# Post-norm attention and routed experts on one core: row maxima 24 steps ahead of the exponentials, shared-bank work and GpSimd splits in another order

## The chip, the core and the metric

The kernel runs on one core of a Trainium2 chip. The metric is the device time of one execution in microseconds (us); lower is better. Engines are named as in the profile: PE (TensorE matmul) with PEld (its weight loads), DVE (VectorE), ACT (ScalarE), POOL (GpSimd) and SP (SyncE, which here only issues DMAs).

## What is computed

Sixteen sequences of 512 rows and 128 columns go through attention with 16 heads of rank 8, a layer norm over the sum with the input, eight experts of which each row takes two, and a second layer norm.

```python
zq, zk, zv = q @ V, k @ V, v @ V
att = einsum('bhqr,bhkr->bhqk', zq, zk) / sqrt(rank)
att = softmax(att, axis=-1)
y_r = einsum('bhqk,bhkr->bhqr', att, zv)
...
x = layernorm(x + attention(x))
topk_scores, topk_idx = top_k(softmax(x @ gate_w.T), 2)
...
h = relu(einsum('td,ehd->teh', xf, w1) + b1)
expert_out = einsum('teh,edh->ted', h, w2) + b2
x = layernorm(x + combine(expert_out))
```

## The kernel before

The kernel has an attention stage, which also routes the rows to their experts, and after it an expert stage and a last norm, which the change leaves alone. The attention stage is a software pipeline over the 16 batches, written out: every engine runs `body(b)` for b from -2 to 17, and each body walks 32 steps s (eight pairs of heads by four blocks of 128 rows). Inside `body(b)` the flags `cur`, `nxt`, `proj`, `prev` and `prev2` say whether batch b, b+1, b+2, b-1 and b-2 exist, and so which work is there.

In each step PE makes two pairs of matmuls into a ring of three PSUM banks, `score_ps`. `scores(s)` (L578) is the transposed scores of batch b, from which ACT makes the exponentials (L687, `probs`). `maxima(s)` (L594) is the scores of batch b+1, from which DVE takes row maxima (L853, `row_max`, called a reduction below). So maxima run 32 steps, a whole batch, ahead of exponentials. Half a batch of maxima (16 steps) is transposed on PE (`max_transpose`, L540), negated on DVE (`neg`, L700), split in three bf16 parts on POOL (`split_max`, four instructions of L388 to L394) and written by six one-row DMAs of SP into `q_stack` (`max_rows`, L944), so that the score matmul subtracts the maximum itself. `scores(0)` waits for the first half's rows, `scores(16)` for the second half's. Every second step PE adds `av` (L556), probabilities by values.

One further bank, `misc_ps`, is shared by everything else. At each odd step PE may put one thing there (`misc(s)`: x transposed, the q, k and v projections, y transposed, the output projection, ranks, logits), and ACT or DVE empties it one step later. On DVE the even steps hold these and the small routing work: `choose(n, k)`, k from 0 to 20, picks the two experts of every row in pairs of instructions placed just ahead of a step's reduction, and `route` (from s = 18) makes row addresses. On POOL stand in one order per body: `split_max(b, 1)`, `x_bo`, `split_q` (four instructions of `q_parts`, as soon as ACT has copied `q_f`, L664), the norm's `rstd`, `split_k`, `split_max(b+1, 0)`, and eight indirect DMAs that scatter rows (`routed_d`, L923). SP issues the loads of `x_in`, `k_stack` and `q_stack` (L956), the stores of the parts (L951) and `max_rows`, also in a fixed order. In body(-1), where maxima run without exponentials, PE also transposes the expert weights from step 16 on (L607), once both loads of them have landed (L985 and L986).

All waits are semaphores, so each engine's order is what is written. The waits that matter are these: `scores(s)` waits for the reduction two steps before (the bank it takes over), `maxima(s)` for the exponential one step before, and at a batch's first step `scores(0)` waits for the last reduction of all, since the ring restarts with bank 0.

Of the kernel before, what the change touches and what calls it, by code (L numbers as in the profile page):

```python
# [5 lines left out]
B, T, D = 16, 512, 128  # L6
# [11 lines left out]
HALF = STEPS  # L18
POS = 8
# [52 lines left out]
def build_layer(nc, x, wq, bq, wk, bk, wv, bv, wo, bo, u, v, gate_w, w1, b1, w2, b2, out):  # L72
# [19 lines left out]
    with top:  # L92
# [30 lines left out]
        with att:  # L123
# [289 lines left out]

            with nc.Block() as block:  # L414
                @block.tensor
                def _(pe):
                    def body(b, cur, nxt, proj, prev, prev2):
                        n1, n2, p1, p2 = b + 1, b + 2, b + -1, b + -2

                        def misc(s):  # L420

                            if s == 1 and cur:
                                wait(pe, S["red_done"], b.count(STEPS, STEPS))
                                if prev:
                                    wait(pe, S["yn_sb"], p1.count(HG, 3))
                                else:
                                    wait(pe, S["negmax_sb"], b.count(2, 1))
                                max_transpose(1)
                            if s == 3 and prev:
                                if cur:  # L430
                                    wait(pe, S["negmax_sb"], b.count(2, 2))
                                else:
                                    wait(pe, S["yn_sb"], p1.count(HG, 3))
                                y_transpose(p1, 3)
                            if s == 5 and proj:
                                pe.wait_ge(x_loaded[n2.parity], n2.count_parity(16, 16))
                                if prev:
                                    wait(pe, S["yn_sb"], p1.count(HG, 4))
                                elif cur:
                                    wait(pe, S["negmax_sb"], b.count(2, 2))  # L440
                                else:
                                    wait(pe, S["k_sb"], n1.count(1, 1))
                                for t in range(QT):
                                    last = nc.tensor.transpose(misc_ps[:, t * P:(t + 1) * P], x_in[n2.parity][:, t, :], ident[:, :])
                                last.then_inc(S["xt_done"], 1)
                            if s == 7 and prev:
                                if proj:
                                    wait(pe, S["xt_sb"], n2.count(1, 1))
                                wait(pe, S["yn_sb"], p1.count(HG, 4))
# [3 lines left out]
                            if s == 9 and proj:  # L453
                                pe.wait_ge(S["xt_sb"], n2.count(1, 1))
                                if prev:
                                    wait(pe, S["ynt_sb"], p1.count(1, 1))
                                nc.tensor.matmul(misc_ps[:, :], wq_t[:, :], x_t[n2.parity][:, :], start=True, stop=True).then_inc(S["q_done"], 1)
                            if s == 11 and prev:
                                pe.wait_ge(S["ynt_sb"], p1.count(1, 1))
                                if proj:  # L460
                                    wait(pe, S["q_sb"], n2.count(1, 1))
# [3 lines left out]
                            if s == 13 and cur:  # L465
                                if prev:
                                    wait(pe, S["res_ready"], p1.count(1, 1))
                                else:
                                    wait(pe, S["q_sb"], n2.count(1, 1))
                                y_transpose(b, 0)  # L470
                            if s == 15 and proj:
                                wait(pe, S["q_sb"], n2.count(1, 1))
                                if cur:
                                    wait(pe, S["yn_sb"], b.count(HG, 1))
                                nc.tensor.matmul(misc_ps[:, :], wk_t[:, :], x_t[n2.parity][:, :], start=True, stop=True).then_inc(S["k_done"], 1)
                            if s == 17 and prev2:
                                if proj:
                                    wait(pe, S["k_sb"], n2.count(1, 1))
                                elif cur:
                                    wait(pe, S["yn_sb"], b.count(HG, 1))  # L480
                                elif prev:
                                    wait(pe, S["res_ready"], p1.count(1, 1))
                                else:
                                    wait(pe, S["logits_sb"], p2.count(1, 1))
# [9 lines left out]
                            if s == 19 and nxt:  # L494
                                if prev2:
                                    wait(pe, S["slot_step"], p2.count(8, 2))
                                elif proj:
                                    wait(pe, S["k_sb"], n2.count(1, 1))
                                wait(pe, S["xt_sb"], n1.count(1, 1))
# [3 lines left out]
                            if s == 21 and cur:  # L503
                                if nxt:
                                    wait(pe, S["v_sb"], n1.count(1, 1))
                                else:
                                    wait(pe, S["slot_step"], p2.count(8, 2))
                                y_transpose(b, 1)
                            if s == 23 and nxt:
                                pe.wait_ge(S["red_done"], n1.count(STEPS, STEPS // 2))  # L510
                                if cur:
                                    wait(pe, S["yn_sb"], b.count(HG, 2))
                                else:
                                    wait(pe, S["v_sb"], n1.count(1, 1))
                                max_transpose(0)
                            if s == 25 and prev:
                                if nxt:
                                    wait(pe, S["negmax_sb"], n1.count(2, 1))
                                elif cur:
                                    wait(pe, S["yn_sb"], b.count(HG, 2))  # L520
                                else:
                                    wait(pe, S["slot_step"], p2.count(8, 2))
                                pe.wait_ge(S["x1_ready"], p1.count(QT, QT))
                                for t in range(QT):
                                    last = nc.tensor.transpose(misc_ps[:, t * P:(t + 1) * P], rows[p1.parity][0][:, t, 0:D], ident[:, :])
                                last.then_inc(S["x1t_done"], 1)
                            if s == 27 and prev:
                                pe.wait_ge(S["x1t_sb"], p1.count(1, 1))
                                for t in range(QT):
                                    last = nc.tensor.matmul(misc_ps[:, t * E:(t + 1) * E], x1_t[:, t * P:(t + 1) * P], gate_t[:, :], start=True, stop=True)  # L530
                                last.then_inc(S["logits_done"], 1)
                            if s == 29 and cur:
                                if prev:
                                    wait(pe, S["logits_sb"], p1.count(1, 1))
                                else:
                                    wait(pe, S["negmax_sb"], n1.count(2, 1))
                                y_transpose(b, 2)
# [23 lines left out]
                        def scores(s):  # L561
                            c = 2 * (s // GROUP) + s % 2
                            kb = s % GROUP // 2
                            if s == 0:
                                wait(pe, S["red_done"], b.count(STEPS, STEPS))
                            elif s == 1:
                                wait(pe, S["exp_done"], b.count(STEPS, 0))
                            elif nxt:
                                wait(pe, S["red_done"], n1.count(STEPS, s - 1))
                            elif s == 2:  # L570
                                wait(pe, S["red_done"], b.count(STEPS, STEPS - 1))
                            else:
                                wait(pe, S["exp_done"], b.count(STEPS, s - 2))
                            if s % (STEPS // 2) == 0:
                                pe.wait_ge(maxrow_loaded[s // (STEPS // 2)], b.count(MAX_LOADS, MAX_LOADS))
                            for a in range(2):
                                at = slice(a * ROWS, (a + 1) * ROWS)
                                last = nc.tensor.matmul(score_ps[2 * s % 3][:, a, :], k_stack[b.parity][at, c, kb * P:(kb + 1) * P],  # L578
# [3 lines left out]
                        def maxima(s):  # L582
                            c, g = divmod(s, QT)
                            if s % GROUP == 0:
                                pe.wait_ge(stack_loaded[s // GROUP], n1.count(LOADS, LOADS))
                            if not cur:
                                wait(pe, S["red_done"], n1.count(STEPS, s - 1))
                            elif s == 0:
                                wait(pe, S["red_done"], b.count(STEPS, STEPS if not prev else STEPS - 1))
                            else:  # L590
                                wait(pe, S["exp_done"], b.count(STEPS, s))
                            for a in range(2):
                                at = slice(a * ROWS, (a + 1) * ROWS)
                                last = nc.tensor.matmul(score_ps[(2 * s + 1) % 3 if cur else s % 2][:, a, :], q_stack[n1.parity][at, c, g * P:(g + 1) * P],  # L594
                                                        k_stack[n1.parity][at, c, :], start=True, stop=True, tile_position=(a * ROWS, 0))
# [15 lines left out]
                        for s in range(STEPS):  # L611
                            if cur:
                                scores(s)
                            if nxt:
# [665 lines left out]
```

## Time and profile before

| | us |
|---|---|
| three runs | 1219.59, 1218.85, 1216.17 (median 1218.85) |
| the profiled execution, its own time | 1213.83 |
| its span, first to last instruction | 1212.0 |
| DVE busy in the span | 1013.8 |
| PE busy in the span | 1036.8 |
| ACT busy in the span | 894.0 |
| POOL busy in the span | 582.7 |

The attention stage fills the span up to about 864 us, a short run-out follows, and the expert stage begins at about 903 us. Busy shares over the whole span mix these stages; what the change is worth has to be read in one batch of the attention stage, from reduction to reduction on DVE.

### The profile page before, as it was taken

How to read it: one execution, taken by the hardware profiler on the slowest of the kernel's cores; microseconds unless marked ns; L12 is line 12 of the kernel's file. 1: busy time of each engine (PE TensorE's matmuls, PEld its weight loads, DVE VectorE, ACT ScalarE, POOL GpSimd, SP SyncE). 2: the span in 40 equal slices, each digit the busy share in tenths (PEclk: the TensorE clock that was granted, in tenths of full speed). 3: DMA queues.
4: the chain of work that ended last, by engine and by line, in shares of the span. 5: the costliest groups of instructions: out<-in, count | busy, mean ns of one | idle time of the engine just before them, and what ended most of it. 6: DMA issues, size and time to landing. Idle time of an engine off the chain costs nothing. (4 is left out here: it accounts for less than half of the span.)

```text
span 1212.0 us, 24700 instructions
## 1 busy us (share of the span) xinstructions
PE 1036.8 (86%) x7709; PEld 507.6 (42%) x7709; DVE 1013.8 (84%) x2339; ACT 894.0 (74%) x1113; POOL 582.7 (48%) x780
## 2 busy tenths in 40 slices
PE   3379889899898998999989989897629999999967
PEld 2032222222232322222222223232219999999952
DVE  1588899999999999999999999994258888888845
ACT  1047778787787777887778778778529999999927
POOL 2133224444444545345444554422356777777745
PEclk9999999999999999999999999999959999999989
DMA  2842232423424244232342342300022222222246
GB/s 66 269 147 56 89 101 71 129 54 112 125 71 118 58 126 134 54 107 78 107 133 53 107 121 77 113 8 22 21 67 71 68 69 70 69 70 69 67 170 257
DMA packets 108790, 114.31 MB, mean 94 GB/s; under 512 B 19816, under 2 KB 82066, under 8 KB 108704
## 3 DMA queue, kind: packets, MB, share of 16 engines
q1 hardware_dynamic: 99104, 92.10, 26.4%
q0 software_dynamic: 8448, 16.93, 4.0%
q10 hardware_dynamic: 1152, 4.19, 0.9%
q8 instruction: 47, 0.77, 0.3%
q14 instruction: 39, 0.32, 0.1%
HBM read 64.45 MB, written 48.44 MB: 93 GB/s over the span
## 5 line engine op out<-in xcount | busy, mean ns | idle before, releaser
L853 DVE TENSOR_REDUCE row_max<-score_ps 128x2 f32<-128x1024 f32 x512 | 614.2, 1217 | 48.9 <-PE score_ps L594 44.4
L687 ACT ACTIVATE probs<-score_ps 128x1024 f32<-128x1024 f32 x512 | 519.3, 1024 | 140.6 <-PE score_ps L578 131.4
L556 PE MATMUL av_ps<-probs,v_one 128*9 128x512 f32 x2048 | 268.8, 597 | 9.2 <-ACT probs L687 9.2
L578 PE MATMUL score_ps<-q_stack,k_stack 64*128 64x512 bf16 x1024 | 199.2, 387 | 51.6 <-DVE row_max L853 47.3
L594 PE MATMUL score_ps<-k_stack,q_stack 64*128 64x512 bf16 x1024 | 200.1, 388 | 44.9 <-ACT probs L687 20.2
L1140 ACT ACTIVATE w_cur<-experts 128x1156 f32 x136 | 158.5, 1167 | 41.0 <-PEq L414 20.8
L578 PEld LDWEIGHTS score_ps<-q_stack,k_stack 64*128 64x128 bf16 x1024 | 48.6, 92 | 333.8 <-DVE row_max L853 187.0
L1236 POOL DMA_INDIRECT y_d<-y_out,place x136 | 137.1, 1008 | 43.5 <-issue 43.5
L923 POOL DMA_INDIRECT routed_d<-rows,slot_i x128 | 124.6, 974 | 47.0 <-issue 38.6
L1097 PE MATMUL up_ps<-xt_sb,w_cur 128*128 128x128 f32 x1088 | 145.6, 277 | 0.0
L1105 PE MATMUL down_ps<-w_cur,hidden_r 128*128 128x128 f32 x1088 | 143.4, 275 | 0.0
L1097 PEld LDWEIGHTS up_ps<-xt_sb,w_cur 128*128 128x128 f32 x1088 | 134.2, 194 | 0.0
L1105 PEld LDWEIGHTS down_ps<-w_cur,hidden_r 128*128 128x128 f32 x1088 | 132.3, 192 | 0.0
L388 POOL TENSOR_TENSOR max_parts<-neg_max,zeros 32x128 bf16<-32x128 f32 x32 | 14.3, 447 | 200.5 <-DVE neg_max L700 200.5
L388 POOL TENSOR_TENSOR q_parts<-q_f,zeros 128x512 bf16<-128x512 f32 x15 | 19.1, 1276 | 174.2 <-ACT q_f L664 174.2
L1194 DVE TENSOR_TENSOR hidden<-up_ps,w_cur 128x512 f32<-128x512 f32 x136 | 93.6, 688 | 2.7 <-PE up_ps L1097 2.7
L594 PEld LDWEIGHTS score_ps<-k_stack,q_stack 64*128 64x128 bf16 x1024 | 51.0, 94 | 93.5 <-ACT probs L687 48.0
L1148 ACT ACTIVATE hidden_r<-hidden 128x512 f32<-128x512 f32 x136 | 85.4, 628 | 5.8 <-DVE hidden L1194 5.0
L1231 POOL TENSOR_TENSOR half_x<-x_rows_sb,halves 128x128 f32<-128x128 f32 x136 | 53.5, 394 | 35.4 <-DVE y_out L1182 26.8
L556 PEld LDWEIGHTS av_ps<-probs,v_one 128*9 128x9 f32 x2048 | 30.5, 88 | 90.5 <-issue 80.2
L1178 DVE TENSOR_TENSOR y_bias<-down_ps,w_cur 128x128 f32<-128x128 f32 x136 | 39.8, 293 | 27.9 <-PE down_ps L1105 27.0
L1088 PE MATMUL xt_ps<-ident,x_rows_sb 128*128 128x128 f32 x136 | 37.8, 278 | 18.9 <-DMA x_rows_sb<-routed_d 18.9
(191 smaller groups left out, 1177.3 us busy)
## 6 DMA issues: line engine op xcount, KB each, us to landing
k_stack<-k_stack_d SPq DMA_DIRECT2D x64, 256.0 KB, 5.6
q_stack<-q_stack_d SPq DMA_DIRECT2D x64, 256.0 KB, 6.6
x_rows_sb<-routed_d SPq DMA_DIRECT2D x136, 65.0 KB
q_stack_d<-q_parts SPq DMA_DIRECT2D x32, 192.0 KB, 2.8
k_stack_d<-k_parts SPq DMA_DIRECT2D x32, 192.0 KB, 2.8
x_in<-L_attn_x SPq DMA_DIRECT2D x16, 256.0 KB, 6.5
q_stack_d<-q_parts SPq DMA_DIRECT2D x32, 128.0 KB, 2.5
k_stack_d<-k_parts SPq DMA_DIRECT2D x32, 128.0 KB, 2.6
```

What stands on the lines that cost most here:

```text
L556: last = nc.tensor.matmul(av_ps[32 * g:32 * g + V_COLS, :], v_one[n.parity][:, kb, HG * hg + g, :], probs[:, (2 * j + g // 2) % P_RING, g ...
L578: last = nc.tensor.matmul(score_ps[2 * s % 3][:, a, :], k_stack[b.parity][at, c, kb * P:(kb + 1) * P], q_stack[b.parity][at, c, :], start= ...
L594: last = nc.tensor.matmul(score_ps[(2 * s + 1) % 3 if cur else s % 2][:, a, :], q_stack[n1.parity][at, c, g * P:(g + 1) * P], k_stack[n1.p ...
L687: nc.scalar.activation(probs[:, s % P_RING, :, :], score_ps[2 * s % 3][:, :, :], ACT.Exp).then_inc(S["exp_done"], 1)
L853: nc.vector.tensor_reduce(row_max[:, s // (STEPS // 2), :, s % (STEPS // 2)], score_ps[(2 * s + 1) % 3 if cur else s % 2][:, :, :], AX.X, ...
L923: nc.gpsimd.indirect_dma_start(routed_d, bass.IndirectOffsetOnAxis(ap=slot_i[p2.parity][:, w, t:t + 1], axis=0), rows[p2.parity][w][:, t, ...
L1097: last = nc.tensor.matmul(up_ps[u % 4][:, h * P:(h + 1) * P], w_cur[u][:, h * P:(h + 1) * P], xt_sb[u % 2][:, :], start=True, stop=True)
L1105: last = nc.tensor.matmul(down_ps[u % 2][:, :], hidden_r[u % 4][:, h, :], w_cur[u][:, HID + h * D:HID + (h + 1) * D], start=(h == 0), stop ...
L1140: nc.scalar.activation(w_cur[u][:, :], experts[:, bass.ds(e, 1), :].rearrange("p a h -> p (a h)"), ACT.Copy).then_inc(M["w_copied"], 1)
L1148: nc.scalar.activation(hidden_r[u % 4][:, :, :], hidden[u % 4][:, :, :], ACT.Relu).then_inc(M["relu_out"], 1)
L1194: nc.vector.tensor_tensor(hidden[u % 4][:, :, :], up_ps[u % 4][:, :].rearrange("p (h t) -> p h t", t=P), w_cur[u][:, B1].unsqueeze(2).to_b ...
L1236: nc.gpsimd.indirect_dma_start(y_d, bass.IndirectOffsetOnAxis(ap=place[u][:, :], axis=0), y_out[u][:, :], None, bounds_check=2 * B * T - 1 ...
```

## The change

A constant `LAG = 24` takes the place of the whole-batch lead. The reduction that belongs to step s of body b is now number 32b + s + 24 counted over all batches, so a body works on the last eight maxima of its own batch in steps 0 to 7 and on the first 24 of the next batch after that. Body(-1) starts its maxima at step 8, and body(15) has maxima in its first eight steps. The ring of `score_ps` banks runs on over the batches (`exp_bank`, `max_bank`), and `scores(0)` waits, as any step does, for the reduction two steps before.

With this the work that depends on maxima moves: the second half's `max_transpose` from step 1 to 9 and `neg` from 2 to 10, the first half's from 23 and 24 to 25 and 26. Transposing x moves from step 5 to 1 and q from 9 to 5; x1 transposed goes from 25 to 27 and the logits from 27 to 31. `choose` 0 and 1 now stand at step 0 of the next body and 2 to 20 at its steps 3 to 12, in place of steps 28 and 31 and 0 to 8. On POOL `split_q` comes ahead of `split_max(b, 1)`, and `split_max(b+1, 0)` stands behind the third scatter, not ahead of the first. On SP the stores of the q parts come ahead of the second half's rows, and the next stacks ahead of the first half's rows.

```diff
+LAG = 24
...
+            def maximum_at(b, s):
+                m = b.c * STEPS + s + LAG
+                return m if 0 <= m < B * STEPS else None
+
+            def exp_bank(b, s):
+                return score_ps[2 * (b.c * STEPS + s) % 3]
+
+            def max_bank(b, s):
+                return score_ps[s % 2] if b.c < 0 else score_ps[(2 * (b.c * STEPS + s) + 1) % 3]
...
+                        def emptied(s):
+
+                            order = ((1, proj, "xt_sb", n2, 1, 1), (3, prev, "yn_sb", p1, HG, 4), (5, proj, "q_sb", n2, 1, 1),
...
-                            if s == 0:
-                                wait(pe, S["red_done"], b.count(STEPS, STEPS))
-                            elif s == 1:
-                                wait(pe, S["exp_done"], b.count(STEPS, 0))
-                            elif nxt:
-                                wait(pe, S["red_done"], n1.count(STEPS, s - 1))
...
+                            at_step = b.c * STEPS + s
+                            if at_step == 0:
+                                pe.wait_ge(S["red_done"], LAG)
+                            elif at_step > 1 and at_step - 2 + LAG < B * STEPS:
+                                pe.wait_ge(S["red_done"], at_step - 1 + LAG)
+                            elif at_step > 1:
+                                pe.wait_ge(S["exp_done"], at_step - 2)
...
-                            if s == 6 and proj:
+                            if s == 2 and proj:
                                 act.wait_ge(S["xt_done"], n2.count(1, 1))
...
-                            if s == 10 and proj:
+                            if s == 6 and proj:
                                 act.wait_ge(S["q_done"], n2.count(1, 1))
...
-                            if s == 30 and prev:
-                                act.wait_ge(S["logits_sb"], p1.count(1, 1))
+                            if s == 2 and prev2:
+                                act.wait_ge(S["logits_sb"], p2.count(1, 1))
...
-                            if s == 2 and cur:
+                            if s == 10 and cur:
                                 neg(b, 1)
-                            if s <= 8 and prev2:
-                                for k in (2 * s + 4, 2 * s + 5):
+                            if s == 0 and prev2:
+                                choose(p2, 0)
+                                choose(p2, 1)
+                            if 3 <= s <= 12 and prev2:
+                                if s == 3:
+                                    dve.wait_ge(S["exps_sb"], p2.count(1, 1))
+                                for k in (2 * s - 4, 2 * s - 3):
...
-                        if cur:
-                            split_max(b, 1)
                         if prev:
                             pool.wait_ge(xres_loaded[p1.parity], p1.count_parity(16, 16))
...
                         if proj and not is_first(b):
                             split_q(nc.gpsimd, pool, n2)
+                        if cur:
+                            split_max(b, 1)
...
                         if nxt:
-                            wait(sp, S["sm_done"], b.count(STEPS, STEPS))
+                            wait(sp, S["st_done"], b.count(STEPS, 0))
                             stacks(n1, HG - 1)
...
                             stacks(n2, 2)
+                        if nxt:
+                            max_rows(n1, 0)
```

Three places show how instructions moved. The first is DVE at the start of a batch in the middle of the run: `row_max` is the reduction, and `tied`, `tied_w`, `chosen` and `others` are instructions of `choose`. Before:

```order
L853 TENSOR_REDUCE row_max<-score_ps 128x2
L757 TENSOR_TENSOR tied<-gate_p,best 128x32
L759 TENSOR_TENSOR tied_w<-tied,prefer 128x32
L853 TENSOR_REDUCE row_max<-score_ps 128x2
L700 TENSOR_SCALAR neg_max<-misc_ps 32x128
L761 TENSOR_REDUCE first<-tied_w 128x4
L763 TENSOR_TENSOR chosen_0<-tied_w,first 128x32
L853 TENSOR_REDUCE row_max<-score_ps 128x2
L765 SCALAR_TENSOR_TENSOR others<-chosen_0,gate_p 128x32
```

The same stretch of DVE now, steps 0 to 4:

```order
L732 TENSOR_TENSOR logits<-misc_ps,top_logit 128x32
L841 TENSOR_REDUCE row_max<-score_ps 128x2 x3
L736 TENSOR_REDUCE gate_sum<-exps 128x4
L738 RECIPROCAL gate_inv<-gate_sum 128x4
L841 TENSOR_REDUCE row_max<-score_ps 128x2
L740 TENSOR_TENSOR gate_p<-exps,gate_inv 128x32
L743 TENSOR_REDUCE best<-gate_p 128x4
L694 RECIPROCAL inv_sum<-misc_ps 128x16
L697 TENSOR_TENSOR y_norm<-misc_ps,inv_sum 128x4x32
```

Three reductions of a batch's start now stand in a row with nothing between them. Further on DVE, steps 6 to 11 of the change read:

```order
L750 TENSOR_REDUCE first<-tied_w 128x4
L752 TENSOR_TENSOR chosen_0<-tied_w,first 128x32
L841 TENSOR_REDUCE row_max<-score_ps 128x2
L754 SCALAR_TENSOR_TENSOR others<-chosen_0,gate_p 128x32
L743 TENSOR_REDUCE best<-others 128x4
L841 TENSOR_REDUCE row_max<-score_ps 128x2
L746 TENSOR_TENSOR tied<-others,best 128x32
L748 TENSOR_TENSOR tied_w<-tied,prefer 128x32
```

These stood at steps 2 to 4 before, and at steps 9 to 11 there were reductions alone. The third place is POOL from the end of one body's scatters on. Before:

```order
L923 DMA routed_d<-rows_1,slot_i 66688x130 x4
L388 TENSOR_TENSOR max_parts<-neg_max,zeros 32x128
L390 TENSOR_TENSOR max_rest<-neg_max,max_parts 32x128
L392 TENSOR_TENSOR max_parts<-max_rest,zeros 32x128
L394 TENSOR_TENSOR max_parts<-max_rest,max_parts 32x128
L902 TENSOR_TENSOR x_bo<-x_res,bo_b 128x512
L388 TENSOR_TENSOR q_parts<-q_f,zeros 128x512
```

And now:

```order
L909 DMA routed_d<-rows_1,slot_i 66688x130 x4
L888 TENSOR_TENSOR x_bo<-x_res,bo_b 128x512
L389 TENSOR_TENSOR q_parts<-q_f,zeros 128x512
L391 TENSOR_TENSOR rest<-q_f,q_parts 128x512
L393 TENSOR_TENSOR q_parts<-rest,zeros 128x512
L395 TENSOR_TENSOR q_parts<-rest,q_parts 128x512
L389 TENSOR_TENSOR max_parts<-neg_max,zeros 32x128
```

The split of q, which waits for ACT's copy at step 6 (step 10 before), stands ahead of the split of the second half's maxima.

## Rows read from the trace of the kernel before

**Rows 1.** Page, costliest group: busy us, mean ns | idle before, what ended it

```profile
L853 DVE TENSOR_REDUCE row_max<-score_ps 128x2 f32<-128x1024 f32 x512 | 614.2, 1217 | 48.9 <-PE score_ps L594 44.4
```

**Rows 2.** Busy time by stretch: start:end, length, engines' busy us (count), clock, DMA

```profile
core 0: us, PE busy (x) PEld busy (x) DVE busy (x) ACT busy (x) POOL busy (x), PEclk, DMA share, GB/s
43.76:85.45 41.69, 30.45 (x149) 13.27 (x149) 37.46 (x35) 11.57 (x20) 11.41 (x12) 1.00 0.66 199
577.50:626.78 49.28, 44.59 (x332) 13.70 (x329) 47.03 (x85) 38.99 (x48) 23.50 (x28) 1.00 0.34 99
...
822.60:833.04 10.44, 8.26 (x61) 2.14 (x59) 5.30 (x18) 8.70 (x10) 3.42 (x6) 1.00 0.04 11
```

**Rows 3.** Timeline of DVE, one batch: start us, us, instruction [idle before <-releaser]

```profile
577.50 1.23 DVE L853 TENSOR_REDUCE row_max<-score_ps 128x2 f32<-128x1024 f32 x1 [0.39 <-PE score_ps L594]
...
580.55 0.46 DVE L763 TENSOR_TENSOR chosen<-tied_w,first 128x32 f32<-128x32 f32 x1
...
593.93 1.23 DVE L853 TENSOR_REDUCE row_max<-score_ps 128x2 f32<-128x1024 f32 x1 [0.32 <-PE score_ps L594]
...
604.58 1.13 DVE L728 SCALAR_TENSOR_TENSOR shift<-mean_var,rstd 128x4 f32<-128x4 f32 x1
...
612.34 2.35 DVE L853 TENSOR_REDUCE row_max<-score_ps 128x2 f32<-128x1024 f32 x2
...
618.77 1.23 DVE L853 TENSOR_REDUCE row_max<-score_ps 128x2 f32<-128x1024 f32 x1 [0.29 <-PE score_ps L594]
```

**Rows 4.** Timeline of POOL, the same batch

```profile
580.51 0.45 POOL L388 TENSOR_TENSOR max_parts<-neg_max,zeros 32x128 bf16<-32x128 f32 x1 [2.58 <-DVE neg_max L700]
...
592.60 1.28 POOL L388 TENSOR_TENSOR q_parts<-q_f,zeros 128x512 bf16<-128x512 f32 x1 [8.84 <-ACT q_f L664]
...
596.56 1.16 POOL L394 TENSOR_TENSOR q_parts<-rest,q_parts 128x512 bf16<-128x512 f32 x1
...
604.40 1.29 POOL L392 TENSOR_TENSOR k_parts<-rest,zeros 128x512 bf16<-128x512 f32 x1
```

**Rows 5.** By line, DVE L763 and L728: count, ns min/median/max, first and last start

```profile
L763 DVE TENSOR_TENSOR chosen<-tied_w,first x32: 191/194/464, 183.9 to 882.4; 128x32 f32<-128x32 f32 x32
```

```profile
L728 DVE SCALAR_TENSOR_TENSOR shift<-mean_var,rstd x16: 152/1130/1132, 159.2 to 873.1; 128x4 f32<-128x4 f32 x16
```

**Rows 6.** Timelines of PE and of ACT, the same batch, at its start and around q

```profile
578.59 0.38 PE L594 MATMUL score_ps<-k_stack,q_stack 64*128 64x512 bf16 x2
...
580.07 0.39 PE L594 MATMUL score_ps<-k_stack,q_stack 64*128 64x512 bf16 x2 [0.56 <-ACT probs L687]
...
590.67 1.12 PE L457 MATMUL misc_ps<-x_t,wq_t 128*128 128x512 f32 x2
```

```profile
578.50 0.60 ACT L634 ACTIVATE y_sb<-av_ps 128x512 f32<-128x512 f32 x1 [0.19 <-PE av_ps L556]
...
585.53 0.59 ACT L656 ACTIVATE x_t<-misc_ps 128x512 f32<-128x512 f32 x1
...
591.84 0.69 ACT L664 ACTIVATE q_f<-misc_ps,bq_c 128x512 f32<-128x512 f32 x1
```

**Rows 7.** Timeline of SP's issues, the same batch: start, us of issuing, count

```profile
597.74 3.91 SPq L951 DMA_DIRECT2D q_stack_d<-q_parts  x6
...
617.17 3.97 SPq L944 DMA_DIRECT2D q_stack<-max_parts  x6
```

**Rows 8.** Line L944, `max_rows`, all its issues: us from issue to landing

```profile
DMA to landing us min/median/max: 1.6/1.7/3.0
```

**Rows 9.** Timeline of the first maxima and the first expert transposes, body(-1)

```profile
42.61 8.03 SPq L986 DMA_DIRECT2D probs<-L_ffn_w  x1
...
64.04 0.47 PE L607 MATMUL score_ps<-ident,probs 128*128 128x128 f32 x1
```

**Rows 10.** Line L986, the second load of expert weights

```profile
DMA to landing us min/median/max: 17.2/17.2/17.2
```

More of the change, by code:

```diff
@@ L445, in misc @@
                                 last.then_inc(S["xt_done"], 1)
+                            if s == 3 and prev:
+                                emptied(s)
+                                y_transpose(p1, 3)
+                            if s == 5 and proj:
+                                pe.wait_ge(S["xt_sb"], n2.count(1, 1))
+                                emptied(s)
+                                nc.tensor.matmul(misc_ps[:, :], wq_t[:, :], x_t[n2.parity][:, :], start=True, stop=True).then_inc(S["q_done"], 1)
                             if s == 7 and prev:
-                                if proj:
-                                    wait(pe, S["xt_sb"], n2.count(1, 1))
-                                wait(pe, S["yn_sb"], p1.count(HG, 4))
+                                pe.wait_ge(S["yn_sb"], p1.count(HG, 4))
+                                emptied(s)
                                 for t in range(QT):
@@ L452, in misc @@
                                 last.then_inc(S["ynt_done"], 1)
[L453 to L457, printed above, removed]
+                            if s == 9 and cur:
+                                pe.wait_ge(S["red_done"], b.count(STEPS, STEPS))
+                                emptied(s)
+                                max_transpose(1)
                             if s == 11 and prev:
                                 pe.wait_ge(S["ynt_sb"], p1.count(1, 1))
-                                if proj:
-                                    wait(pe, S["q_sb"], n2.count(1, 1))
+                                emptied(s)
                                 for t in range(QT):
@@ L582, in maxima @@
                         def maxima(s):
[L583 to L589, printed above, removed]
+                            n, m = Batch(0, maximum_at(b, s) // STEPS), maximum_at(b, s) % STEPS
+                            c, g = divmod(m, QT)
+                            if m % GROUP == 0:
+                                pe.wait_ge(stack_loaded[m // GROUP], n.count(LOADS, LOADS))
+                            at_step = b.c * STEPS + s
+                            if at_step < 0:
+                                wait(pe, S["red_done"], at_step + LAG - 1)
+                            elif at_step == 0:
+                                pe.wait_ge(S["red_done"], LAG)
                             else:
[L591 removed]
+                                pe.wait_ge(S["exp_done"], at_step)
                             for a in range(2):
                                 at = slice(a * ROWS, (a + 1) * ROWS)
[L594 to L595 removed]
+                                last = nc.tensor.matmul(max_bank(b, s)[:, a, :], q_stack[n.parity][at, c, g * P:(g + 1) * P],
+                                                        k_stack[n.parity][at, c, :], start=True, stop=True, tile_position=(a * ROWS, 0))
                             last.then_inc(S["sm_done"], 1)
@@ L613, in body @@
                                 scores(s)
-                            if nxt:
+                            if maximum_at(b, s) is not None:
                                 maxima(s)
@@ L917, in body @@
                             pool.wait_ge(S["copied"], p2.count(1, 1))
-                        if nxt:
-                            split_max(n1, 0)
-                        if prev2:
-                            for w in range(2):
-                                for t in range(QT):
+                        for w in range(2):
+                            for t in range(QT):
+                                if prev2:
                                     nc.gpsimd.indirect_dma_start(
@@ L925, in body @@
                                         rows[p2.parity][w][:, t, :], None).then_inc(scattered[p2.parity], 16)
+                                if w == 0 and t == 2 and nxt:
+                                    split_max(n1, 0)
                     schedule(pool, body)
```

137 lines of the change are left out of this document (49 added, 88 removed).

## The prediction

> **What bounds the kernel now.** The change lies in the attention stage alone, so the page is read first for its costliest group and then one batch in the middle of the run. The group is the reduction on DVE: 512 of them, 614.2 us busy [rows 1]. The busy time by stretch is next: one middle batch, from its first reduction to the next batch's first, takes 49.28 us, and DVE is busy for 47.03 of them, PE for 44.59 and ACT for 38.99 [rows 2]. So DVE sets a batch's length and PE is close behind. Whatever lengthens DVE's row of work, or leaves it waiting, is paid twelve to fifteen times. The timeline of DVE shows where it still waits: 0.39 us ahead of the batch's first reduction, 0.32 at step 11 and 0.29 at step 27 (a like one follows at step 29), each for PE's `maxima` [rows 3]. The whole of DVE's idle time, 49.28 less 47.03, is 2.25 us a batch, and no reordering can win more there than this.
>
> The same timeline holds a second cost that no idle time shows. `shift` takes 1.13 us where its shortest takes 0.152, with a median of 1.130 over sixteen [rows 3, 5]; it started at 604.58 and ended at 605.71, and POOL's third instruction of `split_k` ran from 604.40 to 605.69 [rows 4]. One of the two `chosen`, usually 0.194 us, took 0.46 from 580.55 on, beside POOL's `max_parts` of 580.51 to 580.96 [rows 3 to 5]. Both are DVE instructions with two inputs in SBUF, and both end just after the POOL instruction does. So DVE can stand still inside an instruction while POOL splits.
>
> The Trainium skill, page "SBUF — State Buffer", section "Who interferes with whom", states this as a rule: a DVE instruction with two SBUF inputs and a GpSimd instruction that reads SBUF exclude each other, and whichever starts first keeps the port to its end. The two rows above agree with it.
>
> **What the change removes, per batch.** The ring that runs on takes away the wait of the first reduction: 0.39 us [rows 3]. Moving the q matmul (1.12 us of PE, [rows 6]) from step 9 to 5 and `choose` to steps 9 to 12 puts DVE work beside PE's heavy steps, and the wait at step 11 goes: 0.32 us [rows 3]. `chosen` no longer meets `split_max`: 0.46 less 0.19, so 0.27 us [rows 3, 5]. Together 0.98 us. The waits at steps 27 and 29 I leave as they are: x1 and the y transpose still follow one another on PE there.
>
> **What it adds at a batch's start.** Steps 0 to 2 lose their `choose` pairs and `neg`, so three reductions stand in a row, 1.13 us apart if nothing holds them (two took 2.35, one takes 1.22, [rows 3]). PE can't feed them so fast. `maxima(1)` ended at 578.59 plus 0.38, which is 1.47 us after the first reduction's start at 577.50, so the second one waits 0.34 [rows 3, 6]. `maxima(2)` had to wait for the exponential, which stood behind the `y_sb` copy of 0.60, and ended at 580.07 plus 0.39, 1.49 after the one before: 0.36 more [rows 6]. Ahead of the exponential of step 2 now stands the `x_t` copy (0.59, at step 6 before, [rows 6]) and the small `exps`: an estimate of 0.3 for the fourth reduction. Sum 1.0 us. It is nothing if PE gets further ahead than in the row, and 1.5 if x lands late, since its transposes come four steps sooner; I take 1.0.
>
> **What it adds around step 6.** `split_q` is four POOL instructions, 592.60 to 597.72, thus 5.1 us [rows 4]. They start when ACT has copied `q_f`; PE's matmul (1.12), the copy (0.69) and a tenth put that 1.95 us behind `maxima(5)` now [rows 6]. After the two pairs and the normalising of step 4 DVE should be some 0.8 us behind PE, so its reduction of step 5 ends, and `chosen` comes up, 0.8 + 1.13 + 0.2 = 2.1 us behind `maxima(5)`: 0.2 into the first split. It waits about 1.0. From there DVE and POOL walk in step, since a reduction with its pair takes some 1.4 us and a split 1.16 to 1.29: `others` and `tied` lose some 0.1 each, `tied_w` nothing or a whole 1.16. `split_max`, four instructions of 0.45, follows `neg` of step 10 and meets the two `rows` of step 11: 0.3 to 0.75. Sum 1.4 to 3.1, of which I take 2.0. The bounds are 0, if DVE is first each time, and 3.6, if nearly every one waits.
>
> By the skill's rule taken without the timing, eight such instructions would each lose half a split on average: five times 0.62 and three times 0.22, which makes 3.8 in place of 2.0 and the time 22 us longer. The row of `shift` shows instead one fixed loss in batch after batch, so I go by the timing.
>
> **The sum.** A batch gains 0.98 and loses 1.0 + 2.0, so it is 2.0 us longer. Only bodies 2 to 13 have both `choose` and `split_q`: 12 x 2.0 = 24 us. Bodies 0, 1 and 14 lose the start's 1.0 against 0.71: 1 us.
>
> The two ends of the stage gain little. In body(-1) eight maxima fewer run alone, 9 us by the pitch. But PE reaches the expert transposes sooner than their weights: the load issued at 42.61 landed 17.2 us later, at 59.8, and PE began at 64.04 before [rows 9, 10]. So 4.2 us can be won, not 9. Then the rows of the first half stand on SP's queue behind six stack loads, and I expect body(0) to start only about 1 us sooner than the 85.45 of before [rows 2]. At the other end eight more steps carry reductions: they took 10.44 us in body(15) and will take a quarter of a batch, 12.3 [rows 2], so 1.9 more. The run-out gets 0.5 longer, an estimate, since `choose` ends later in it. Together 1.4 us, with bounds of -6 (the start gains all that it can) and +6.
>
> In all 24 + 1 + 1.4 = 26 us. On the profiled execution, 1213.83 us, that is 1240. The median of the three runs lies 5.02 us higher at 1218.85, and the same 26 us put on it give the forecast of 1245.
>
> **Rivals.** First, faster. DVE's instruction is the first at each meeting, or `split_q` falls where DVE has only reductions, and PE feeds the batch's start. The place is step 6, and it decides whether `chosen` comes ahead of POOL's first split: my estimate has it 0.2 us behind, which is small. Then a batch is 0.98 shorter, 12 us in all, the ends cost 1.4: 1208. Against it speaks that an early `chosen` leaves `others` to run into the same split one step later. Chance 0.16.
>
> Second, nothing much. One meeting costs about 1.0, the start's waits are half as long and the removed waits pay for both: 1219, within 3.7 us. For it speaks that the removed idle time is seen in rows and the added is worked out. Chance 0.12.
>
> Third, slower still: a wait for rows of maxima takes the bound. `neg` of the second half stands six steps ahead of `scores(16)`, not fourteen. Between them lie POOL's split (2.0 us), SP's six stores of q, 3.91, now ahead of the six row DMAs, 3.97, and a landing of 1.7 [rows 7, 8]. I put the last landing at 0.6 us ahead of need. From 1.5 us of delay on, each us is paid by DVE: 1.0 us over fifteen batches is 15 us more, 1260. Chance 0.14. If the first half's rows or x land late, the price is like.
>
> Fourth, the lead's shortening pays in full, since the weights land sooner: 5 us less than the forecast, 1240. It is part of the range, not a case of its own.
>
> **How the numbers follow.** The forecast has a chance of 0.58, 1245 us. About 0.3%, or 3.7 us, is what a measurement of this kernel can tell from no change. Slower by more than that: 0.58 + 0.14 = 0.72; within it 0.12; faster 0.16. The bounds of the terms give a batch between 0.98 shorter and 0.98 - 1.5 - 3.6, 4.1 longer: 12 us less to 49 more before the ends. Eight times in ten I expect 1210 to 1266: below lies the better half of the first rival, above the meetings' upper bound or late rows.
>
> **What the profile of the change would show.** A middle batch of 51.3 us between first reductions, against 49.28. No wait ahead of the first reduction, but 0.3 us ahead of each of the next three. One `chosen` of about 1.2 us that ends with the first `q_parts`, and a `tied_w` or `rows` that is longer than before. `shift` still at 1.13. Body(-1) with DVE idle until 59.8 while PE waits for the experts' load, and the last batch's first eight steps at 12 us. I am wrong if the DVE instructions of `choose` keep their 0.19 us beside `split_q`, if PE waits for the rows' DMAs at steps 0 or 16, or if the batch stays under 49.3.

## The result and the profile after

The changed kernel takes 1231.28 us (median of 6 runs, 1230.64 to 1232.65) against 1218.93 of the kernel before (6 runs on the same chip, 1216.17 to 1223.5). The ratio is 1.010, 95% interval 1.008 to 1.012: slower by 12 us where 26 were forecast. The sign is right, the size is not, and 1231 lies inside the range.

The profiled execution took 1230.03 us with a span of 1228.3; before it was 1213.83 with 1212.0. So the two profiles lie 16.2 us apart and the medians 12.35. Both differences need an explanation, and they are not the same one. One run further on, of e9, took 1367.5 us at a mean granted clock of 0.752 and is left out of its figures.

Windows of the changed kernel, columns as in [rows 2]: body(-1) from the first reduction to the first one of body(0), and a middle batch.

```profile
44.07:83.37 39.30, 24.76 (x127) 12.41 (x125) 28.31 (x27) 9.69 (x18) 6.57 (x8) 0.97 0.77 237
534.98:585.79 50.81, 44.63 (x332) 13.66 (x329) 48.80 (x85) 38.96 (x48) 23.48 (x28) 1.00 0.34 95
```

Body(-1) takes 39.30 us, 41.69 before [rows 2]. A middle batch is 50.82 us against 49.28. DVE is busy 48.8 us of it, 47.03 before; PE and ACT are as busy as they were. So the 1.54 us are time in which DVE's own instructions run longer, not time in which it waits: its idle time fell from 2.25 to 2.01. The groups of instructions by line say which ones: count, then busy us and mean ns.

```profile
L841 DVE TENSOR_REDUCE row_max<-score_ps 128x2 f32<-128x1024 f32 x512 | 615.6, 1219 | 52.1 <-PE score_ps L583 48.1
...
L752 DVE TENSOR_TENSOR chosen<-tied_w,first 128x32 f32<-128x32 f32 x32 | 18.2, 568 | 1.1
L748 DVE TENSOR_TENSOR tied_w<-tied,prefer 128x32 f32<-128x32 f32 x32 | 17.1, 534 | 1.1
```

`row_max` is what it was in [rows 1], to 2 ns. `chosen` and `tied_w` come 32 times each, and these two names hold nearly all of the loss. Where it is, the timeline of DVE shows in one batch (start us, us, instruction, [idle before]):

```profile
585.79 1.23 DVE L841 TENSOR_REDUCE row_max<-score_ps 128x2 f32<-128x1024 f32 x1
587.31 1.23 DVE L841 TENSOR_REDUCE row_max<-score_ps 128x2 f32<-128x1024 f32 x1 [0.29 <-PE score_ps L583]
588.79 1.23 DVE L841 TENSOR_REDUCE row_max<-score_ps 128x2 f32<-128x1024 f32 x1 [0.26 <-PE score_ps L583]
...
590.31 1.23 DVE L841 TENSOR_REDUCE row_max<-score_ps 128x2 f32<-128x1024 f32 x1
...
595.06 1.20 DVE L752 TENSOR_TENSOR chosen<-tied_w,first 128x32 f32<-128x32 f32 x1
596.18 1.21 DVE L841 TENSOR_REDUCE row_max<-score_ps 128x2 f32<-128x1024 f32 x1
...
598.76 0.18 DVE L746 TENSOR_TENSOR tied<-others,best 128x32 f32<-128x32 f32 x1
598.98 1.10 DVE L748 TENSOR_TENSOR tied_w<-tied,prefer 128x32 f32<-128x32 f32 x1
...
601.34 0.19 DVE L752 TENSOR_TENSOR chosen<-tied_w,first 128x32 f32<-128x32 f32 x1
```

and the timeline of POOL in the same batch:

```profile
594.93 1.28 POOL L389 TENSOR_TENSOR q_parts<-q_f,zeros 128x512 bf16<-128x512 f32 x1 [8.32 <-ACT q_f L653]
...
598.88 1.16 POOL L395 TENSOR_TENSOR q_parts<-rest,q_parts 128x512 bf16<-128x512 f32 x1
```

Read the ends. The first `chosen` starts 0.13 us after the first split of q and ends 0.05 behind its end (596.26 and 596.21). `tied_w` starts 0.10 after the fourth split and ends 0.04 behind it. The second `chosen`, with no split beside it, takes 0.19. `tied`, which also reads two tiles, starts 0.12 ahead of the fourth split and keeps its 0.18. So an instruction of DVE with two tiles stands still where POOL's started first, and not where its own did; below, such an overlap is called a meeting. Beside this the starts of reductions tell the rest: no wait ahead of the first, 0.29 and 0.26 ahead of the second and third, none ahead of the fourth.

### The profile page after: what moved, and what is told of

It reads as the page before. It is cut to its first block and busy times, and to the rows that moved or that the text cites. A ratio compares the mean times of both kernels' runs of the same rounds, so it can differ in the third digit from the quotient of the medians.

```text
span 1228.3 us, 24714 instructions
## 1 busy us (share of the span) xinstructions
PE 1037.1 (84%) x7709; PEld 508.6 (41%) x7709; DVE 1033.5 (84%) x2339; ACT 893.5 (73%) x1113; POOL 582.0 (47%) x780
## 5 line engine op out<-in xcount | busy, mean ns | idle before, releaser
L565 PEld LDWEIGHTS score_ps<-q_stack,k_stack 64*128 64x128 bf16 x1024 | 48.8, 93 | 350.9 <-DVE row_max L841 213.5
```

Source lines behind the costliest of these rows:

```text
L565: last = nc.tensor.matmul(exp_bank(b, s)[:, a, :], k_stack[b.parity][at, c, kb * P:(kb + 1) * P], q_stack[b.parity][at, c, :], start=True, ...
```

## The experiments

Each is compared with runs of the kernel before made beside it: their median is 1218.82 us for e1 to e4, 1219.68 for e5 to e8 and 1218.38 for e9 and e10.

**e1: the splits of q behind the choice.** On POOL:

```
+                        if cur:
+                            split_max(b, 1)
                         if proj and not is_first(b):
+                            if prev2:
+                                pool.wait_ge(S["choice_done"], p2.count(1, 1))
                             split_q(nc.gpsimd, pool, n2)
-                        if cur:
-                            split_max(b, 1)
```

and on SP `max_rows(b, 1)` ahead of the stores of q.

> The changed kernel, but POOL's four splits of q stand behind the choice of experts (split_max of the second half first, and split_q waits for choice_done), and SP issues the second half's rows of maxima ahead of the q stores. All else as in the change. Theory A, POOL and DVE exclude each other when DVE reads two tiles: chosen falls from about 1.2 us to 0.2, tied_w from 1.1 to 0.2, a batch from 50.8 to 48.9 us, twelve of them 23 us: about 1208 us, 0.98 of the kernel before. Theory B, the batch is longer because PE has less lead at its start and the reductions wait for it: the batch stays at 50.8 and the time at 1231. A split of q that meets shift or another reduction's neighbours instead would land between, 1215 to 1225.

Measured: 1206.59 us (1204.97 to 1208.61), 0.990 of the kernel before, interval 0.988 to 0.992. By line (count, ns min/median/max), e1:

```profile
L752 DVE TENSOR_TENSOR chosen<-tied_w,first x32: 191/192/196, 188.5 to 875.5; 128x32 f32<-128x32 f32 x32
```

and its middle batch:

```profile
521.60:570.52 48.92, 44.88 (x332) 13.76 (x328) 46.92 (x86) 38.80 (x48) 23.47 (x28) 1.00 0.34 96
```

No `chosen` is longer than 196 ns any more and no `tied_w` than 194, DVE's busy time falls by 1.9 us and the batch by as much. The waits of 0.29 and 0.26 at the second and third reduction are still there. So theory A holds, and B, with everything else of the change in place, does not: without the meetings the change would have been a gain.

**e2: the lead alone put back.**

```
-LAG = 24
+LAG = 32
```

> The changed kernel with LAG = 32 in place of 24: the order of the shared bank, of POOL and the running ring stay. If the loss of a batch comes from what stands beside choose (theory A), the steady batch stays at 50.8 us, body(-1) runs eight more maxima alone (about +1.4 us at the start, as before) and the run-out takes back its 1.4 us: 1231 within 3. If it comes from the shorter lead (theory B: the start waits of 0.55 us and more), the batch falls to about 49.3 and the time to 1213.

Measured: 1235.27 us (1233.66 to 1236.66), 1.013 of before, interval 1.011 to 1.016. A middle batch of e2:

```profile
541.43:592.25 50.82, 44.64 (x332) 13.66 (x330) 48.81 (x85) 39.00 (x48) 23.50 (x28) 1.00 0.32 96
```

The batch is the same to 0.01 us: the shorter lead costs nothing in it. The forecast of 1231 within 3 was missed, by 4 us that lie mainly in the start: the first exponential came at 88.40 us, in the changed kernel at 82.94 and before at 84.36. SP's order, stacks ahead of rows, is that of the change; e3 below, with a lead of 32 and this order alone, starts at 88.61. So with stacks first the lead of 24 starts 5.5 us sooner than that of 32, of which body(15) gives back 1.1.

**e3 and e5: stacks first, in the kernel before.** In body, on SP (e3; in e5 body(-1) keeps the rows first):

```
-                        if nxt:
-                            max_rows(n1, 0)
                         if proj:
...
                             stacks(n2, 2)
+                        if nxt:
+                            max_rows(n1, 0)
```

They ask why the medians differ by less than the profiles. In the profile of before PE waits for the loads of the q stack three times besides the start (PE's waits by line: us in total, times, longest); the longest of these is at 230.91, and DVE's first reduction of that batch waits 1.58 us in place of 0.39:

```profile
PE score_ps L594 <- DMA q_stack<-q_stack_d: 16.6, 4, 14.4
```

```profile
230.91 0.39 PE L594 MATMUL score_ps<-k_stack,q_stack 64*128 64x512 bf16 x2 [1.02 <-DMA q_stack<-q_stack_d]
...
231.34 1.23 DVE L853 TENSOR_REDUCE row_max<-score_ps 128x2 f32<-128x1024 f32 x1 [1.58 <-PE score_ps L594]
```

16.6 less the start's 14.4 is 2.2 us. The changed kernel has only the one wait at its start:

```profile
PE score_ps L583 <- DMA q_stack<-q_stack_d: 9.8, 1, 9.8
```

> The kernel before with one move on SP: the stack loads of batch n+2 (three pairs) stand ahead of the first half's rows of maxima. Theory C, the 5 us by which the runs of the kernel before lie above its profile, and their spread, come from the stacks' loads that land after the batch's first maxima want them: then the batches of 50.4 us go, the median falls to about 1213 and the runs lie within 2 us. Rival: the surplus is something else, the time stays at 1219 with the same spread of 6 us; or the rows now land late at step 0 and it is slower.

Measured: 1215.21 us (1213.81 to 1216.75, 12 runs), 0.997 of before, interval 0.996 to 0.998. All middle batches are 49.26 to 49.28, but the first exponential comes at 88.61, 4.25 us later, and the 1213 of the forecast was missed by 2. So e5 leaves the start alone:

> The kernel before with the stacks of batch n+2 ahead of the first half's rows of maxima, but not in body(-1), where the rows stay first. In e3_stacks_first the first exponential came 4.25 us later (88.61 against 84.36), since the rows there waited behind six loads, while no batch was 50.4 any more. Theory C (the surplus of the kernel before over its profile is stack loads that land late): all batches at 49.27, first exponential at 84.4, 1215.2 less 4.25, thus 1211, with a spread of 3 us. Rival: part of the 3.6 us won by e3 is something else, then 1214 or more.

Measured: 1212.14 us (1211.52 to 1215.26), 0.9945 of before, interval 0.993 to 0.996, with the first exponential at 84.97. The batch that took 50.46 us before (180.88 to 231.34) is as short as the others in e5:

```profile
181.61:230.85 49.24, 44.59 (x332) 13.71 (x328) 46.99 (x84) 38.99 (x48) 23.03 (x27) 1.00 0.34 95
```

The median lies 1.1 us above the forecast and 1.9 below the rival's 1214. An order of loads that changes no instruction takes 7.5 us from the median of before and brings it to within 0.7 of its own profile. So late loads of the stacks cost the median run of before some 7.5 us, and its profiled execution 2.3 to 2.5 (by the two profiles, and by its batches of 50.47, 50.40 and 49.40 us against 49.27, timed between first exponentials). The changed kernel loads its stacks some fifteen steps ahead of need and had none of this: its median lies 1.25 above its profile.

Part of this price goes with a fall of TensorE's clock. The batch of 50.40 us began with PE standing still 1.55 us for DVE and 0.46 for the load, up to 330.09; from 332 to 334 the granted clock was 0.50, the lower of its two levels (1.2 GHz of 2.4), and a pair of score matmuls took 0.61 us in place of 0.39. Not every such wait is followed by a fall: that at 230.91 was not. The runs without a profile point the same way. Of the 23 runs of before beside e1 the two shortest (1214.61 and 1214.77) had a mean clock of 0.977, the three longest (1222.14 to 1222.4) 0.968 or 0.969; four of e5's six had 0.979. Which loads were late in those runs is not shown, as they have no trace.

**e4: the ring alone, in the kernel before.** The waits and the banks count steps over all batches:

```
-  ... score_ps[2 * s % 3][:, a, :] ...
+  ... score_ps[2 * (b.c * STEPS + s) % 3][:, a, :] ...
```

and likewise the other bank, ACT's and DVE's reads, and the waits on them, as in the change.

> The kernel before with the ring of three banks running on over the batches, nothing else. By the term of the prediction the 0.39 us ahead of each batch's first reduction goes: 13 to 15 batches, 5 to 6 us, about 1213. Rival: PE has to wait there for the stacks' load anyway, or DVE pays it at the next steps: the time stays at 1219 within 2.

Measured: 1214.94 us (1209.34 to 1217.95, 12 runs), 0.997 of before, interval 0.996 to 0.9985: 3.9 us, some two thirds of the term, between forecast and rival. The best batches are 48.73, 0.54 shorter, but PE now comes to its batch's start early and waits there for the loads of e3. PE's waits in e4, and the longest of them:

```profile
PE score_ps L591 <- DMA q_stack<-q_stack_d: 28.3, 14, 14.5
```

```profile
623.24 0.39 PE L591 MATMUL score_ps<-k_stack,q_stack 64*128 64x512 bf16 x2 [2.08 <-DMA q_stack<-q_stack_d]
623.56 1.86 PE L556 MATMUL av_ps<-probs,v_one 128*9 128x512 f32 x8
```

Thirteen waits of 13.8 us in all, in place of three of 2.2. Not all of it is paid: bodies 2 to 13, timed between first exponentials, are together 6.1 us longer than twelve of 48.73. The batch that begins with the wait of 2.08 took 51.3; behind that wait, from 623.2 to 627.0, the granted clock was 0.56 and `av`, 1.05 us otherwise, took 1.86.

**e6: `shift` moved to POOL, on top of e1.** DVE's `shift` still meets a split of k in e1 (1.13 us, as in [rows 3]):

```
-                            if s == SCALE_AT and prev:
-                                shift_out(p1)
...
+                            nc.gpsimd.tensor_tensor(neg_mean[:, :], zeros[:, 0:QT], mean_var[:, :, 0], ALU.subtract) ...
...
+                            nc.gpsimd.tensor_tensor(shift[:, :], neg_mean[:, :], rstd[:, :], ALU.mult) ...
```

> e1_q_split_after_choice, and shift (the product of the mean and rstd) is made by POOL in two products of its own ahead of the splits of k, so that DVE has no instruction with two SBUF tiles beside them. Theory A: DVE loses 1.13 us of shift in each of 13 batches, the batch falls from 48.91 to 47.8, 1206.6 less 14.5, thus 1192. Rival: shift's standing still is hidden, as PE is the next to bound: batch 48.5 to 48.9, 1202 to 1206.

Measured: 1201.3 us (1198.82 to 1205.17), 0.985 of before, interval 0.982 to 0.987. The time is 9 us above theory A's 1192 and just under the rival's 1202 to 1206. A good batch of e6 is nearer to theory A's 47.8:

```profile
179.11:227.20 48.09, 45.09 (x332) 13.78 (x329) 45.94 (x85) 38.66 (x48) 23.06 (x29) 1.00 0.33 97
```

DVE is busy 0.98 us less than in e1, and the batch is 0.82 shorter; the 0.16 came back as waiting for PE. Moreover four batches took 0.3 to 1.2 us more. At the start of the first of them x came late (e6, PE):

```profile
277.87 0.66 PE L458 MATMUL misc_ps<-ident,x_in 128*128 128x128 f32 x4 [1.11 <-DMA x_in<-L_attn_x]
```

Of the others one ended with a wait of 0.97 us for rows of maxima, at 613.59, and the next ran at a granted clock of 0.50 from 614 to 616.

**e9: x a batch earlier, on top of e6.**

```
-                        if proj and not is_first(b) and not is_first(p1):
-                            wait(sp, S["xt_done"], b.count(1, 1))
-                            sp.dma_start(x_in[n2.parity][:, :, :], tokens(x_rows, n2))
+                        if not is_first(b) and n3.c < B:
+                            wait(sp, S["xt_done"], n1.count(1, 1))
+                            sp.dma_start(x_in[n3.parity][:, :, :], tokens(x_rows, n3))
```

> e6_shift_on_pool, and SP issues the load of x one batch earlier, so that it has landed long before step 1 wants it. In e6 four of twelve steady batches were 0.3 to 1.2 us longer than 48.09; in one of them the transposes of x at step 1 waited 1.11 us for a load issued 4.7 us before, behind stacks and rows. If that is what makes e6 uneven: batches at 48.1, 4 us less than e6 in its profile, 1197 in the median. Rival: the rows of maxima behind the stacks are what lands late (a wait of 0.97 us for them stood at one batch's start), then some batches stay at 49 and the time at 1200.

Measured: 0.985 of before, interval 0.980 to 0.990, from runs of 1197.39, 1198.0 and 1201.09 us. All twelve middle batches are 48.09 to 48.23, as expected, and PE waits neither for x nor for rows in them; why the rows too are in time is not shown. That the median also gains is not settled: the intervals of e6 and e9 overlap.

**e7 and e10: the start.** On top of e6 and of e9, in body(-1) alone the rows of maxima stand ahead of the stacks:

```
+                        if nxt and not cur:
+                            max_rows(n1, 0)
                         if proj:
                             sp.wait_ge(S["parts_stored"], n2.count(16 * STORES, 16 * STORES))
...
-                        if nxt:
+                        if nxt and cur:
                             max_rows(n1, 0)
```

> e6_shift_on_pool, and in body(-1) alone SP issues the first half's rows of maxima ahead of the six stack loads. By the prediction's reading of the start (the rows stand behind the loads there, the experts' load is the other bound) the first exponential comes 3 us sooner, at 81, and the time is 3 less than e6. Rival: the experts' load, landing near 59.8, is the bound alone: no difference within 1 us.

> e7_rows_first_at_start (rows ahead of the stack loads in body(-1)), and x loaded one batch earlier, as in e9. In e7 the first exponential came 1.9 us sooner than in e6, at 81.58, but body(0) took 53.14 in place of 47.43, since x waited 5.35 us at step 1. With x there, body(0) is 47.5 to 48 and the start gains 1.5 to 2 us against e9: 1195. Rival: body(0) pays the 5 us for the stack loads at step 8 instead: 1199.

Measured: e7 1204.0 us (1201.93 to 1205.86), 0.987 of before, interval 0.985 to 0.989, no gain on e6 where 3 us were forecast. The first exponential came at 81.58 in place of 83.48, but body(0) then stood still for x (e7, PE):

```profile
88.62 1.11 PE L458 MATMUL misc_ps<-ident,x_in 128*128 128x128 f32 x4 [5.35 <-DMA x_in<-L_attn_x]
```

e10, with x there in time: 1195.54 us (1194.03 to 1197.16), 0.982, interval 0.978 to 0.985. First exponential 81.18, in e9 83.61, body(0) 48.04 us. So the rows behind six loads did cost the start some 2 us, and x was next in line. In the medians the gain on e9 is not settled.

**e8: the kernel before, with its lead and order, the ring, e5's order and e6's `shift`.** No new edit.

> The kernel before (lead 32, its own order) with the ring running on (e4), the stacks first as in e5, and shift on POOL as in e6. If e4's uneven batches (48.73 at best, 49.0 to 51.3 in half of them) come from late stack loads, they are even now at 48.73 less 1.13, 47.6, and the time is 1211 less 14 x 0.54 less 14.5: about 1189, a little below e6. Rival: the unevenness stays, 1195 or more.

Measured: 1194.78 us (1193.18 to 1195.76), 0.979 of before, interval 0.977 to 0.981. Its middle batches are all 47.91 to 47.95:

```profile
563.72:611.64 47.92, 44.98 (x332) 13.73 (x328) 45.92 (x84) 38.83 (x48) 23.84 (x30) 1.00 0.37 102
```

So e4's unevenness was most likely the loads. The batch is 0.3 longer than forecast, since the gain of `shift` on e4's 48.73 was 0.81, as in e6, and not 1.13; the time is 6 us longer, of which that explains 4. It beats both kernels, and so does e10; between these two the runs show no difference. That is no test of the lead alone: they differ in more, and in e8 `chosen` still takes 0.46 beside `split_max`.

## Why the prediction was right in sign and wrong in size

Against the profiled execution the forecast was +26 and +16.2 came; against the median +12.35.

- **The meetings of `choose` with the splits of q: right in kind, and in size partly by luck.** Forecast 2.0 a batch, picked from 1.4 to 3.1. Measured 2.01: `chosen` +1.00, as forecast; `tied_w` +0.91, left open as nothing or 1.16; the `rows` together +0.1, forecast 0.3 to 0.75; `others` and `tied` nothing, forecast 0.1 each. The first rival (faster, `chosen` ahead of the split) failed by 0.13 us, the time by which the split was first. e1, where they don't meet, measured 1206.6, near that rival's 1208, but by another sum: its batch is 48.91 and not the rival's 48.30, and it has no late loads. The Trainium skill's page "SBUF — State Buffer", section "Who interferes with whom", says that a DVE instruction with two SBUF inputs and a GpSimd instruction that reads SBUF exclude each other and that the first keeps the port. The rows agree: each long instruction ends within 0.05 us of POOL's, and the `row_max` at 596.18, which reads PSUM beside the second split, takes 1.21 us as it does alone. The two `rows` show both orders in all 13 batches that have them: the one that starts 0.21 us behind a split of the maxima took some 0.26 us, the one that starts 0.02 ahead of the next its usual 0.17.
- **The waits taken away: right.** The 0.39 and 0.32 are gone, and 0.38 in place of 0.27 was freed at the first `chosen` and `tied`: 1.09 for 0.98.
- **The new waits at the start of a batch: the first step that failed.** "Sum 1.0 us" measured 0.55: 0.29 and 0.26, and no wait at the fourth reduction. PE's pace was read rightly: the first three reductions start 1.52 and 1.48 us apart, forecast 1.47 and 1.49. But 0.34 and 0.36 were taken as distance beyond 1.13, while the waits taken away were read as idle time, in which the same two are 0.29 and 0.26. And the 0.3 of the fourth left out that the order of the change puts `gate_sum` and `gate_inv` ahead of it; it started with no wait for PE. A batch is then 2.01 + 0.55 - 1.09 = 1.47 longer, and 1.54 was measured; the reductions' 2 ns, 32 times, are most of the rest. Twelve batches gave 18.5 us in place of 24. Bodies 0, 1 and 14, timed between their first exponentials, came out 0.5 shorter in all, not 1 longer.
- **The ends: right in sum, two terms of it by luck.** First exponential 1.4 us sooner (forecast 1), the expert transposes at 59.48 after a wait of 5.31 us for their weights (forecast 59.8). The last reduction ended 12.3 us after the first exponential of body(15), as said. From the last exponential to the expert stage 1.4 us more, not 0.5, body(15) 1.0, not 1.9: these two errors cancel. Together +1.0, forecast +1.4. The bound of -6 does not follow from the 4.2 us that the start could win, which give -1.8, nor does the fourth rival's 5 us.
- **The transfer to the median: the step that failed most.** "The same 26 us put on it give the forecast of 1245" took the 5.02 us between profile and median for a constant of the kernel. They were late loads of the stacks, as e5 shows by taking them away; the change takes them away too, since it issues `stacks` earlier. The rows stood in the trace of before (a first reduction late by 1.58 us, the loads behind `max_rows` on SP), in batches other than the one that was read. In the profile this removed some 2.4 us; in the medians another 5.0 - 1.25 = 3.8, the difference of the two surpluses.

The account: 26 - 5.5 (start waits, twelve batches) - 1.5 (bodies 0, 1, 14) - 0.4 (ends) - 2.4 (late loads in the profile) = 16.2; less 3.8 = 12.4, measured 12.35.

The third rival, late rows of maxima, did not come: in the changed kernel PE waits for `max_rows` once, at the start (3.4 us). Nor did x land late there, which the prediction priced at 0.5 us a batch; it did in e6 and e7, where the batch is shorter.

## What to carry to other kernels

Before a median is moved by what one profile shows, ask what lies between the two: look through all repetitions of a stage, not a typical one, for waits that occur in some of them, and whether the change touches their cause. When instructions of two engines that exclude each other are put side by side, the order of their starts is the price: here a start 0.13 us behind the split cost `chosen` 1.00 us, and a semaphore that keeps POOL's work behind DVE's was worth 25 us. A stage that is shortened calls up the next late load; have all loads well ahead before judging the edit.

## What was not expected

The lead of the maxima over the exponentials, which the change is named for, costs and gains nothing in a middle batch: 50.82 us with 24 and with 32 steps. The ring, taken alone, turns three waits for loads into thirteen. And of `shift`, 1.13 us of DVE each batch, only 0.82 was to be had when it was moved away.
